# Cross-attention with a feed-forward block: the first half's output remainder behind the turned maxima, and value groups 2 and 3 issued together

## The chip, the cores and the metric

The kernel runs on one core of one Trainium2 chip. The metric is the device time of one execution in microseconds (us): 355.59 us is the median of three runs of the kernel before (355.49 to 355.74).

## What is computed

A block with cross-attention and a feed-forward part, in fp32. The queries come from x (4 batches, 1024 rows, 256 columns), keys and values from a context of 77 rows per batch; there are 16 heads of 16 columns.

```python
q  = layernorm(x, ln_q_g, ln_q_b) @ Wq.T
kv = layernorm(ctx, ln_kv_g, ln_kv_b) @ Wkv.T
attn = softmax(einsum('bhqd,bhkd->bhqk', q, k) * HD ** -0.5)
x = x + (attn @ v) @ Wo.T + bo
x = x + silu(x @ W1.T + b1) @ W2.T + b2
```

## The kernel before

The 4096 query rows are eight chunks of 512 rows, two to a batch, each held as four tiles of 128 rows. Products in fp32r take operands that are split into a rounded part ("hi") and what is left ("lo", the remainder); a product is then three matmuls: hi by hi, hi by lo and lo by hi. ScalarE (ACT) writes most hi parts, VectorE (DVE) subtracts to get the remainders.

The chunks are pipelined by hand. After a prologue, which brings the first two chunks under way with an order of its own, `phases` (L237) runs phases p = 2 to 9. The first four are two turns of a loop with two phases each, the others are written out. Every engine has a `part1` and a `part2`, and the order of the calls in them is the order of the engine's instructions; nothing else plans the work, and engines wait for each other by semaphores alone.

- `part1(core, down, nxt, prev)`: the exponentials and value products of chunk `core` (its softmax core), the down projection of the chunk two before it, and for the chunk one before it (`prev`) the output projection (`project_o`, L1134) and the turning of the result (`turn_x2`, L1147). On TensorE (L1291 to L1305): down tiles 0 and 1, `project_o`, pairs 0 and 1, down tile 2, and so on, then in a loop over j = 1, 2, 3 the pairs 2j and 2j+1, value group j-1 and down tile 4+j.
- `part2(tail, front, up, new_batch)`: the rest of that core (`tail`), the front of the next chunk (`front`: turning and projecting x, scores, row maxima), and the up projection of the previous chunk (`up`). On TensorE (L1320 to L1336): turning of x half 0, value group 3, turning of x half 1, up tiles 0 and 1, the query projection, then up tiles with a tile of scores (`scores`, L1000) between them, and last the turning of the maxima (`turn_max`, L1028).

A phase is called steady here when it has a core and a successor: p = 2 to 6. Phase 7 has a core and no successor (`front` is None).

The two paths around the change:

1. **Maxima.** `find_max` (L711, instruction at L715) reduces the scores of one row tile on VectorE, in two reductions, for the scale of the softmax. When all four tiles are done TensorE turns the maxima into rows (L1032), VectorE copies them out of PSUM (`turned_max`, L721), and the SP queue sends them with eight DMAs (`send_max`, L309) to where the pairs of the next phase read them (`pair_scores`, L1081).
2. **Attention output.** TensorE's value products (`values`, L1118, instruction at L1128) make four groups of four heads each, in column tiles of 32; a group goes to PSUM bank A or B, and VectorE saves it (`save_o`, L780). The SP queue gathers the saved groups (`gather_o`, L264), the row sums are inverted on VectorE (L784) and spread back by DMAs (`rows_of_inv`, `spread_inv`). Then for each half k of the output VectorE scales it (`scale_o`, L789), ScalarE copies its hi part (`scaled_hi`, L629) and VectorE subtracts the remainder (`o_lo`, L808). `project_o` waits for both remainders before its first matmul:

```python
def project_o(c, banks, halves=(0, 1)):
    pe.wait_ge(S["o_lo_ready"], upto(c, KT, KT))
```

On VectorE the two paths share one queue. At the end of a steady `part2` the order before the change is: maxima of tiles 0 and 1, scaling of half 0, maxima of tile 2, remainder of half 0, maxima of tile 3, copy of the turned maxima, scaling of half 1, remainder of half 1, then the split of hidden activations (`split_h`, L765, instructions L771 and L773). The prologue's end (L879 to L888) has the same order for its chunk. At the start of `part2` VectorE saves group 2, does the first remainder of x (`turned_lo`, L702), saves group 3, and does the second remainder of x; the query projection (L990) waits for both.

The value products read the exponentials; a group waits for these lines, where `exp_ready` counts the exponentials of pairs and `o_raw_ready` the saved groups:

```python
if j >= 2:
    pe.wait_ge(S["o_raw_ready"], upto(core, QT, j - 1))
pe.wait_ge(S["exp_ready"], upto(core, NP, 2 * j + 2))
```

Other lines that occur below: L1264 the down projection, L1114 the up projection, L963 all plain turnings, L997 the scores, L563 the exponentials, L822 the residual add behind the down projection.

Of the kernel before, what the change touches and what calls it, by code (L numbers as in the profile page):

```python
# [30 lines left out]
QT = C // P  # L31
KT = D // P
# [38 lines left out]
def build(nc, x, ctx_in, wqT, wkvT, woT, w1T, w2T, params, bo_d, b2_d, out):  # L71
# [4 lines left out]
    with es:  # L76
# [592 lines left out]
        def _(dve):  # L669
# [30 lines left out]
            def turned_lo(c, banks, k):  # L700
                dve.wait_ge(S["xt_hi_ready"], upto(c, KT, k + 1))
                dve.tensor_tensor(xt[1][:, k, :], banks[k], f32(xt[0][:, k, :]), ALU.subtract  # L702
                                  ).then_inc(S["xt_lo_ready"], 1)
# [7 lines left out]
            def find_max(c, q, ts=(0, 1)):  # L711

                for t in ts:
                    dve.wait_ge(S["s_ps"], upto(c, QT * KT, KT * q + t + 1))
                    dve.tensor_reduce(neg_max[:, q, :].rearrange("p (a h) -> p a h", a=2)[:, :, QPT * t:QPT * t + QPT],  # L715
                                      PAIR[t][:, :, 0:HPT // 2 * NK].rearrange("p a (h k) -> p a h k", k=NK),
                                      AX.X, ALU.max, negate=True).then_inc(S["max_ready"], 1)

            def turned_max(c, bank):
                dve.wait_ge(S["mt_ps"], upto(c, 1, 1))  # L720
                dve.tensor_copy(neg_max_t, bank[0:H, :]).then_inc(S["mt_ready"], 1)  # L721
# [54 lines left out]
            def save_o(c, *js):  # L776
                if c is not None:
                    for j in js:
                        dve.wait_ge(S["pv_ps"], upto(c, QT, j + 1))
                        dve.tensor_copy(o_raw[:, j, :], BANK[AB[j % 2]]).then_inc(S["o_raw_ready"], 1)  # L780
# [5 lines left out]
            def scale_o(c, t):  # L786
                dve.wait_ge(o_loaded[t], beyond_first(c, 32, 32))
                dve.wait_ge(inv_loaded[t], beyond_first(c, 16, 16))
                dve.tensor_tensor(o_raw[:, 2 * t, :], packed(c, t), repeated(c, t), ALU.mult  # L789
                                  ).then_inc(S["o_scaled"], 1)  # L790
# [14 lines left out]
            def o_lo(c, k):  # L805

                dve.wait_ge(S["o_hi_ready"], upto(c, KT, k + 1))
                dve.tensor_tensor(xt[1][:, k, :], CD_BANKS[k] if known(c, FIRST) else o_raw[:, 2 * k, :],  # L808
                                  f32(xt[0][:, k, :]), ALU.subtract).then_inc(S["o_lo_ready"], 1)
# [70 lines left out]
            find_max(THIRD, 1)  # L880
            scale_o(SECOND, 0)
            find_max(THIRD, 2)
            o_lo(SECOND, 0)
            find_max(THIRD, 3)
            turned_max(THIRD, TURNED[0])
            scale_o(SECOND, 1)
            o_lo(SECOND, 1)
            split_h(FIRST, 1)  # L888
# [33 lines left out]

            def part2(tail, front, up, new_batch):
                if tail is not None:
                    for k in range(KT):
                        save_o(tail, 2 + k)
                        if front is not None:
                            turned_lo(front, TURNED, k)
                if up is not None:
                    split_h(up, 0)  # L930
                if tail is not None:
                    invert_sums(tail, 1)
                if front is not None:
                    for t in range(KT):
                        queries_lo(front, PROJ, t)
                    find_max(front, 0)
                    find_max(front, 1)
                if tail is not None and front is None:
                    split_h(up, 1)
                if tail is not None:  # L940
                    scale_o(tail, 0)
                if front is not None:
                    find_max(front, 2)
                if tail is not None:
                    o_lo(tail, 0)
                if front is not None:
                    find_max(front, 3)
                    turned_max(front, TURNED[0])
                if tail is not None and front is None:
                    split_h(up, 2)  # L950
                    split_h(up, 3)
                if tail is not None:
                    scale_o(tail, 1)
                    o_lo(tail, 1)
                if up is not None and (tail is None or front is not None):
                    split_h(up, 1)
# [4 lines left out]
        def _(pe):  # L961
# [289 lines left out]
            def part1(core, down, nxt, prev):  # L1251
                late = prev is not None

                def down_tile(f, halves=(0, 1)):

                    for s in halves:
                        if f == 0:

                            pe.wait_ge(S["h_full_ready"], upto(down, FT, FT - 1 + s))
                        if f % 2 == 0:  # L1260
                            pe.wait_ge(S["h_lo_ready"], upto(down, FT // 2, f // 2 + 1))
                        for q in range(2):
                            for n, (a, w) in enumerate(SPLITS):
                                last = pe.matmul(BANK[CD[s]][:, q * D:(q + 1) * D],  # L1264
                                                 h[a][:, f, (2 * s + q) * P:(2 * s + q + 1) * P], w2[w][:, f, :],
                                                 start=(f == 0 and q == 0 and n == 0), stop=(f == FT - 1 and n == 2),
                                                 skip_group_check=True)
                        if f == FT - 1:
                            last.then_inc(S["y_ps"], 1)

                if core is None:

                    for f in range(FT):
                        down_tile(f, (0,))
                    if late:
                        project_o(prev, AB_BANKS)
                    if not late:
                        for q in range(2):
                            for f in range(FT):
                                for n, (a, w) in enumerate(SPLITS):  # L1280
                                    last = pe.matmul(END[q][:, 0:D], h[a][:, f, (2 + q) * P:(3 + q) * P], w2[w][:, f, :],  # L1281
                                                     start=(f == 0 and n == 0), stop=(f == FT - 1 and n == 2))
                            last.then_inc(S["y_quarter_ps"], 1)
                        return
                    for f in range(FT):
                        if f == 3:
                            turn_x2(prev, AB_BANKS)
                        down_tile(f, (1,))
                    return

                down_tile(0)  # L1291
                down_tile(1)
                project_o(prev, AB_BANKS)
                pair_scores(core, 0)
                pair_scores(core, 1)
                down_tile(2)
                turn_x2(prev, AB_BANKS)
                down_tile(3)
                down_tile(4)
                for j in range(1, QT):  # L1300

                    pair_scores(core, 2 * j)
                    pair_scores(core, 2 * j + 1)
                    values(core, j - 1)
                    down_tile(4 + j)  # L1305

            def part2(tail, front, up, new_batch):
                def up_tiles(*fs):
                    for f in fs:
                        if up is not None:  # L1310
                            up_tile(up, f)

                if tail is None:
                    up_tiles(*range(FT))
                    return
                if front is None:
                    values(tail, 3)
                    up_tiles(*range(FT))
                    return
                pe.wait_ge(S["exp_ready"], upto(tail, NP, NP - 1))  # L1320
                turn_x(front, TURNED, 0)
                values(tail, 3)
                pe.wait_ge(S["exp_ready"], upto(tail, NP, NP))
                turn_x(front, TURNED, 1)
                up_tiles(0, 1)
                project_q(front, PROJ)
                up_tiles(2, 3)
                scores(front, 0, new_batch)
                up_tiles(4)
                scores(front, 1, new_batch)  # L1330
                up_tiles(5)
                scores(front, 2, new_batch)
                up_tiles(6)
                scores(front, 3, new_batch)
                up_tiles(7)
                turn_max(front, TURNED[0])  # L1336
# [34 lines left out]
```

## Time and profile before

| | us |
|---|---|
| median of three runs | 355.59 (355.49 to 355.74) |
| profiled execution | 355.79 |
| its span, first to last instruction | 354.0 |
| TensorE matmul (PE) busy | 345.9 |
| TensorE weight load (PEld) busy | 269.5 |
| VectorE (DVE) busy | 240.4 |
| ScalarE (ACT) busy | 177.8 |
| GpSimd (POOL) busy | 77.3 |

The granted TensorE clock was 1.000 over the whole span, which is the upper of its two levels, 2.4 GHz. Times in timelines are microseconds from the first instruction. The ends of matmuls are modelled, so an idle TensorE shows better in the starts of its weight loads (PEld) than in its busy time. In a timeline the bracket at a row's end is the idle time of the engine just before it, and what ended it.

### The profile page before, as it was taken

To read this page: it belongs to the slowest core of one execution; us is meant where nothing else is said; L and a number is where in the kernel's file an instruction comes from. 1 tells how busy PE (TensorE), PEld (TensorE's weight loads), DVE (VectorE), ACT (ScalarE), POOL (GpSimd) and SP (SyncE) were. 2 spreads that over 40 slices of the span, in tenths; PEclk is the share of its full clock that TensorE was granted. 3 is DMA by queue.
4 is the path that set the end of the run, shared out by engine and by line. 5 is a ranking of instruction groups with operands and counts; after the bars stand their busy time and mean duration, and the time that the engine had idled before them with its cause. 6 is when DMAs were issued, how large, how long until landed. Compare 5 with 4: busy or idle time off the path is not lost.

```text
span 354.0 us, 6097 instructions
## 1 busy us (share of the span) xinstructions
PE 345.9 (98%) x2242; PEld 269.5 (76%) x2242; DVE 240.4 (68%) x422; ACT 177.8 (50%) x232; POOL 77.3 (22%) x63
## 2 busy tenths in 40 slices
PE   7979999999999999999999999999999999999997
PEld 7864356889578875879668876789668886789896
DVE  4995668789467885689557884679657872674451
ACT  6568675544564355635464455644555547431320
POOL 7479315200320008100240007200150020002000
PEclk9999999999999999999999999999999999999999
DMA  7760420452038221571127310570226400430101
GB/s 255 318 255 16 166 80 19 121 154 64 20 110 179 67 61 36 125 207 31 48 95 182 76 60 31 124 213 6 76 93 170 92 4 31 119 42 2 59 0 61
DMA packets 24837, 34.23 MB, mean 97 GB/s; under 512 B 5187, under 2 KB 13943, under 8 KB 24559
## 3 DMA queue, kind: packets, MB, share of 16 engines
q1 hardware_dynamic: 23776, 32.56, 31.5%
q10 hardware_dynamic: 1039, 1.37, 1.1%
q8 instruction: 14, 0.23, 0.3%
q14 instruction: 8, 0.07, 0.1%
HBM read 7.93 MB, written 4.19 MB: 34 GB/s over the span
## 4 chain that ended last, share of the span: by engine, by line
PE 93%; DVE 5%; POOL 1%; issue 1%; ACT 0%; POOLq 0%
PE ps L1264 26%; PE ps L1114 24%; PE ps L1128 9%; PE ps L963 8%; PE ps L1141 7%; PE ps L990 5%; PE ps L1081 5%; PE ps L997 5%; DVE neg_max L715 2%; PE ps L1281 2%; PE ps L1032 1%; PE ps L1099 1%; PE ps L1066 1%; POOL rstd L408 0%; DVE xn L697 0%
## 5 line engine op out<-in xcount | busy, mean ns | idle before, releaser
L563 ACT ACTIVATE probs<-ps 77x1024 f32<-77x1024 f32 x64 | 62.4, 1018 | 56.8 <-PE ps L1081 54.9
L1264 PE MATMUL ps<-w_hi,h_hi 128*128 128x256 f32 x240 | 71.2, 297 | 0.2 <-issue 0.2
L623 ACT ACTIVATE h_full<-ps,par 128x512 f32<-128x512 f32 x64 | 43.7, 688 | 52.2 <-PE ps L1114 52.1
L1264 PE MATMUL ps<-w_lo,h_hi 128*128 128x256 f32 x240 | 67.5, 281 | 0.0
L1264 PE MATMUL ps<-w_hi,h_lo 128*128 128x256 f32 x240 | 67.5, 281 | 0.0
L1264 PEld LDWEIGHTS ps<-w_hi,h_hi 128*128 128x128 f32 x240 | 45.1, 188 | 18.6 <-issue 16.7
L715 DVE TENSOR_REDUCE neg_max<-ps 128x8 fp32r<-128x616 f32 x56 | 42.3, 793 | 9.2 <-PE ps L997 9.2
L1264 PEld LDWEIGHTS ps<-w_lo,h_hi 128*128 128x128 f32 x240 | 45.2, 188 | 0.0
L1264 PEld LDWEIGHTS ps<-w_hi,h_lo 128*128 128x128 f32 x240 | 45.2, 188 | 0.0
L1114 PE MATMUL ps<-x2t_hi,w_hi 128*128 128x512 f32 x128 | 40.8, 400 | 0.0
L1114 PE MATMUL ps<-x2t_hi,w_lo 128*128 128x512 f32 x128 | 40.1, 394 | 0.0
L1114 PE MATMUL ps<-x2t_lo,w_hi 128*128 128x512 f32 x128 | 40.1, 394 | 0.0
L773 DVE TENSOR_TENSOR h_lo<-h_full,h_hi 128x1024 fp32r<-128x1024 f32 x32 | 39.2, 1226 | 1.1
L406 POOL TENSOR_TENSOR var_eps<-mv,eps 128x4 f32<-128x4 f32 x8 | 1.6, 203 | 159.1 <-DVE mv L691 159.1
L771 DVE CAST h_hi<-h_full 128x1024 fp32r<-128x1024 f32 x32 | 22.0, 689 | 20.1 <-ACT h_full L623 20.1
L1128 PE MATMUL ps<-probs,v_ones 77*32 77x512 f32 x256 | 33.9, 604 | 0.0
L472 POOL TENSOR_TENSOR x<-x,b_row 128x1024 f32<-128x1024 f32 x8 | 19.5, 2436 | 61.9 <-PE ps L963 61.9
L1114 PEld LDWEIGHTS ps<-x2t_hi,w_lo 128*128 128x128 f32 x128 | 24.1, 188 | 5.6
L1114 PEld LDWEIGHTS ps<-x2t_lo,w_hi 128*128 128x128 f32 x128 | 24.1, 188 | 5.6
L997 PEld LDWEIGHTS ps<-k_diag,qt_hi 128*128 128x128 f32 x128 | 21.4, 188 | 8.7 <-DVE neg_max L832 4.2
L997 PE MATMUL ps<-k_diag,qt_hi 128*128 128x308 f32 x128 | 27.1, 319 | 0.8 <-DVE neg_max L715 0.6
L780 DVE COPY o_raw<-ps 128x512 f32<-128x512 f32 x30 | 20.0, 670 | 11.3 <-PE ps L1128 11.3
(114 smaller groups left out, 534.1 us busy)
## 6 DMA issues: line engine op xcount, KB each, us to landing
q_stack<-qt_hi SPq DMA_DIRECT2D x32, 256.0 KB, 2.4
x<-in_x SPq DMA_DIRECT2D x8, 512.0 KB, 3.4
q_stack<-qt_lo SPq DMA_DIRECT2D x16, 256.0 KB, 4.9
out<-x SPq DMA_DIRECT2D x7, 512.0 KB, 2.8
h_full<-o_raw SPq DMA_DIRECT2D x14, 128.0 KB, 2.6
h_full<-max_inv SPq DMA_DIRECT2D x7, 256.0 KB, 4.3
h_lo<-o_raw SPq DMA_DIRECT2D x12, 128.0 KB, 2.6
h_lo<-max_inv SPq DMA_DIRECT2D x6, 256.0 KB, 5.0
```

Of the source, the lines that this page charges most:

```text
L563: act.activation(probs[0:NK, g % PTR, :, :], PAIR[g % 2][0:NK], ACT.Exp, scale=SCALE).then_inc(S["exp_ready"], 1)
L623: act.activation(h_full[:, f, :], BANK[CD[f % 2]], ACT.Silu, bias=par[:, B1 + f:B1 + f + 1]).then_inc(S["h_full_ready"], 1)
L715: dve.tensor_reduce(neg_max[:, q, :].rearrange("p (a h) -> p a h", a=2)[:, :, QPT * t:QPT * t + QPT], PAIR[t][:, :, 0:HPT // 2 * NK].rearr ...
L771: dve.tensor_copy(h[0][:, t, :], h_full[:, t, :]).then_inc(S["h_hi_ready"], 1)
L773: dve.tensor_tensor(h[1][:, t, :], h_full[:, t, :], f32(h[0][:, t, :]), ALU.subtract).then_inc(S["h_lo_ready"], 1)
L780: dve.tensor_copy(o_raw[:, j, :], BANK[AB[j % 2]]).then_inc(S["o_raw_ready"], 1)
L963: return pe.transpose(dst, src, f32(ident[0:n, 0:n]))
L997: return pe.matmul(bank[:, 0:HPT // 2 * NK], qt[0][:, t, q * P:(q + 1) * P], k_diag[:, t, HPT // 2 * a:HPT // 2 * (a + 1), :], start=True, ...
L1114: last = pe.matmul(BANK[CD[f % 2]], w1[w][:, k, f * P:(f + 1) * P], x2t[a][:, k, :], start=(n == 0 and k == 0), stop=(n == 2 and k == KT - 1))
L1128: last = pe.matmul(BANK[AB[j % 2]][32 * n:32 * n + 32, :], v_ones[:, 4 * j + n, :, :].rearrange("k d e -> k (d e)"), probs[0:NK, (2 * j + ...
L1141: last = pe.matmul(banks[s][:, q * D:(q + 1) * D], xt[a][:, k, (2 * s + q) * P:(2 * s + q + 1) * P], wo[w][:, k, :], start=(m == 0), stop= ...
L1264: last = pe.matmul(BANK[CD[s]][:, q * D:(q + 1) * D], h[a][:, f, (2 * s + q) * P:(2 * s + q + 1) * P], w2[w][:, f, :], start=(f == 0 and q ...
```

## The change

On VectorE, at the end of each steady `part2` and at the end of the prologue, the remainder of output half 0 goes from its place between the maxima of tiles 2 and 3 to a place behind the copy of the turned maxima, in front of the scaling of half 1. At the start of `part2` the saves of groups 2 and 3 stand together between the two remainders of x. On TensorE, value group 2 is no longer issued in `part1` between pair 7 and down tile 7, but in `part2` directly in front of group 3: in a steady phase behind the turning of x half 0, in phase 7 at the beginning of `part2`. No instruction is added or taken away.

```diff
--- before.py
+++ after.py
@@ -880,9 +880,9 @@
             find_max(THIRD, 1)
             scale_o(SECOND, 0)
             find_max(THIRD, 2)
-            o_lo(SECOND, 0)
             find_max(THIRD, 3)
             turned_max(THIRD, TURNED[0])
+            o_lo(SECOND, 0)
             scale_o(SECOND, 1)
             o_lo(SECOND, 1)
             split_h(FIRST, 1)
@@ -922,10 +922,12 @@
 
             def part2(tail, front, up, new_batch):
                 if tail is not None:
-                    for k in range(KT):
-                        save_o(tail, 2 + k)
-                        if front is not None:
-                            turned_lo(front, TURNED, k)
+                    if front is not None:
+                        turned_lo(front, TURNED, 0)
+                    save_o(tail, 2)
+                    save_o(tail, 3)
+                    if front is not None:
+                        turned_lo(front, TURNED, 1)
                 if up is not None:
                     split_h(up, 0)
                 if tail is not None:
@@ -941,11 +943,10 @@
                     scale_o(tail, 0)
                 if front is not None:
                     find_max(front, 2)
+                    find_max(front, 3)
+                    turned_max(front, TURNED[0])
                 if tail is not None:
                     o_lo(tail, 0)
-                if front is not None:
-                    find_max(front, 3)
-                    turned_max(front, TURNED[0])
                 if tail is not None and front is None:
                     split_h(up, 2)
                     split_h(up, 3)
@@ -1301,7 +1302,8 @@
 
                     pair_scores(core, 2 * j)
                     pair_scores(core, 2 * j + 1)
-                    values(core, j - 1)
+                    if j < QT - 1:
+                        values(core, j - 1)
                     down_tile(4 + j)
 
             def part2(tail, front, up, new_batch):
@@ -1314,11 +1316,13 @@
                     up_tiles(*range(FT))
                     return
                 if front is None:
+                    values(tail, 2)
                     values(tail, 3)
                     up_tiles(*range(FT))
                     return
                 pe.wait_ge(S["exp_ready"], upto(tail, NP, NP - 1))
                 turn_x(front, TURNED, 0)
+                values(tail, 2)
                 values(tail, 3)
                 pe.wait_ge(S["exp_ready"], upto(tail, NP, NP))
                 turn_x(front, TURNED, 1)
```

## Rows read from the trace of the kernel before

**Rows 1.** The page: busy time, share and instructions of engines; chain by engine.

```profile
PE 345.9 (98%) x2242; PEld 269.5 (76%) x2242; DVE 240.4 (68%) x422; ACT 177.8 (50%) x232; POOL 77.3 (22%) x63
...
PE 93%; DVE 5%; POOL 1%; issue 1%; ACT 0%; POOLq 0%
```

**Rows 2.** Timeline, fifth steady phase's end: start us, us, engine, line, work, xcount [idle before].

```profile
272.44 0.70 PEld L997 LDWEIGHTS ps<-k_diag,qt_hi 128*128 128x128 f32 x4
...
273.15 1.50 DVE L715 TENSOR_REDUCE neg_max<-ps 128x8 fp32r<-128x616 f32 x2 [0.45 <-PE ps L997]
...
276.36 0.71 PEld L997 LDWEIGHTS ps<-k_diag,qt_hi 128*128 128x128 f32 x4
276.58 0.68 DVE L808 TENSOR_TENSOR xt_lo<-o_raw,xt_hi 128x512 fp32r<-128x512 f32 x1
...
277.18 1.50 DVE L715 TENSOR_REDUCE neg_max<-ps 128x8 fp32r<-128x616 f32 x2
...
278.74 0.22 PEld L1032 LDWEIGHTS ps<-ident,neg_max 128*16 128x16 f32 x4 [0.46 <-DVE neg_max L715]
...
279.19 0.68 DVE L721 CAST max_inv<-ps 16x512 fp32r<-16x512 f32 x1 [0.50 <-PE ps L1032]
...
279.79 0.67 DVE L789 TENSOR_TENSOR o_raw<-h_lo 128x512 f32<-128x512 f32 x1
...
280.50 0.64 ACT L629 ACTIVATE xt_hi<-o_raw 128x512 fp32r<-128x512 f32 x1 [1.07 <-DVE o_raw L789]
...
281.17 0.69 DVE L808 TENSOR_TENSOR xt_lo<-o_raw,xt_hi 128x512 fp32r<-128x512 f32 x1 [0.70 <-ACT xt_hi L629]
...
281.91 0.30 PEld L1141 LDWEIGHTS ps<-wo_hi,xt_hi 128*128 128x128 f32 x2
```

**Rows 3.** Timeline of weight loads: turning and first projection, prologue's end and third steady end.

```profile
77.35 0.22 PEld L1032 LDWEIGHTS ps<-ident,neg_max 128*16 128x16 f32 x4 [0.48 <-DVE neg_max L715]
...
80.52 0.30 PEld L1141 LDWEIGHTS ps<-wo_hi,xt_hi 128*128 128x128 f32 x2
...
157.76 0.22 PEld L1032 LDWEIGHTS ps<-ident,neg_max 128*16 128x16 f32 x4 [0.47 <-DVE neg_max L715]
...
161.21 0.31 PEld L1141 LDWEIGHTS ps<-wo_hi,xt_hi 128*128 128x128 f32 x2
```

**Rows 4.** Timeline of weight loads around value groups 2 and 3, fifth steady phase.

```profile
257.79 0.16 PEld L1128 LDWEIGHTS ps<-probs,v_ones 77*32 77x32 f32 x8 [0.41 <-issue]
258.78 0.19 PEld L1264 LDWEIGHTS ps<-w_hi,h_hi 128*128 128x128 f32 x1 [0.84 <-issue]
...
260.21 0.46 PEld L963 LDWEIGHTS ps<-ident,xn 128*128 128x128 f32 x4
260.84 0.16 PEld L1128 LDWEIGHTS ps<-probs,v_ones 77*32 77x32 f32 x8 [0.17 <-issue]
261.84 0.42 PEld L963 LDWEIGHTS ps<-ident,xn 128*128 128x128 f32 x4 [0.84 <-issue]
```

**Rows 5.** Timeline of weight loads: groups 2 and 3 together in the prologue.

```profile
57.96 0.16 PEld L1128 LDWEIGHTS ps<-probs,v_ones 77*32 77x32 f32 x8 [0.16 <-issue]
58.42 0.13 PEld L1128 LDWEIGHTS ps<-probs,v_ones 77*32 77x32 f32 x4 [0.30 <-issue]
58.85 0.13 PEld L1128 LDWEIGHTS ps<-probs,v_ones 77*32 77x32 f32 x4 [0.30 <-issue]
59.82 0.30 PEld L1114 LDWEIGHTS ps<-x2t_hi,w_hi 128*128 128x128 f32 x2 [0.84 <-issue]
```

**Rows 6.** Timeline, same phase: last exponentials, save of group 2, second remainder, projection.

```profile
257.67 1.93 ACT L563 ACTIVATE probs<-ps 77x1024 f32<-77x1024 f32 x2 [1.30 <-PE ps L1081]
...
261.65 0.62 DVE L780 COPY o_raw<-ps 128x512 f32<-128x512 f32 x1
...
263.39 0.67 DVE L702 TENSOR_TENSOR xt_lo<-ps,xt_hi 128x512 fp32r<-128x512 f32 x1
...
264.89 0.42 PEld L990 LDWEIGHTS ps<-xt_hi,wq_hi 128*128 128x128 f32 x2
```

**Rows 7.** After phase 7: timeline of DVE; then the chain of waits, TensorE.

```profile
318.25 0.69 DVE L808 TENSOR_TENSOR xt_lo<-o_raw,xt_hi 128x512 fp32r<-128x512 f32 x1 [0.70 <-ACT xt_hi L629]
...
319.09 3.03 PE ps L1141 x24
```

## The prediction

> **What bounds the kernel now.** I read the busy shares and the chain that ended last first. TensorE is busy for 98% of the span and holds 93% of the chain [rows 1]: five nearly equal phases follow each other, and time is won or lost only where TensorE's own sequence gets shorter or where it waits. So I went to the timeline of one phase end, all engines, and followed each wait, and then to the weight loads of TensorE alone around the value groups. "Phase end" below means the stretch from turning the maxima (L1032) to the output projection (L1141); there are six with the edited vector order, one behind the prologue and five behind steady phases.
>
> What the reader is to see at a phase end [rows 2]: the last scores load at 276.36, the vector engine then does the remainder of the first output half (L808, 276.58), then the last maxima (277.18). TensorE sits idle 0.46 us for these maxima, turns them at 278.74, and VectorE copies them at 279.19 after 0.50 us of idleness of its own. Behind that copy stands a serial chain: scaling of the second half 279.79, ScalarE's copy 280.50, the remainder 281.17, and the first projection load at 281.91. The remainder ends at 281.17 + 0.69 = 281.86; the projection starts 0.05 later. **It is the remainder that releases it**, so at this phase end the chain behind the copy already is TensorE's path.
>
> **Part one: the first half's remainder goes behind the copy of the maxima.** Removed in front of the last maxima: one instruction. Its price is the pitch, not the duration: 277.18 - 276.58 = 0.60, and the next one on the other side 279.79 - 279.19 = 0.60; I take 0.61, since the duration of 0.68 or 0.69 overlaps its successor [rows 2].
> What this gives. The last maxima need their scores. In the undelayed case the scores are loaded at 272.44 and the reduction starts at 273.15, after 0.71 [rows 2]. From 276.36 the same 0.71 is 277.07, so the maxima, now at 277.18, can start 0.11 earlier, and the turning with them (TensorE was idle 0.46 there, so it can take all of it). Ends for this gain: 0, and 0.46, all of that idle time; I take 0.11, which comes from the row.
> What it costs. The remainder now waits behind the copy, which waits for TensorE's turning; behind the remainder on VectorE's queue stand scaling, second remainder and the split of the hidden activations. The chain from turning to projection is 281.91 - 278.74 = 3.17 now, as it is behind the prologue, 80.52 - 77.35 = 3.17 [rows 3]. With one more pitch it is 3.78. Turning comes 0.11 earlier, so the projection starts 0.61 - 0.11 = **0.50 later** at such an end. The third steady phase's end is looser: 161.21 - 157.76 = 3.45 [rows 3], TensorE itself being 0.28 later there; it loses 3.78 - 3.45 - 0.11 = 0.22. Five ends of 0.50 and one of 0.22 make 2.72 us. I assign 0.50 to all five although I show two of them here; their pattern is the same.
> Does anything downstream give it back? VectorE runs on without a gap from the remainder into the splits and the residual add, and each of these moves by the same 0.50 as TensorE, so their waiters meet them as before. The eight DMAs with maxima that the SP queue sends after the copy start 0.11 earlier; the first pairs, which need them, come after the projection and so only later. The moved remainder issues no DMA, and nothing of POOL's queue is passed. I cost all this at nothing; if one of these meetings had been hidden, the price is under the 0.50 already counted.
>
> **Part two: value groups 2 and 3 together.** Group 2 now sits between the last pairs and the last down tile, group 3 between the two turnings of x [rows 4]. From group 2 to the next load is 258.78 - 257.79 = 0.99, from group 3 261.84 - 260.84 = 1.00. In the prologue the same two groups are already issued together: 57.96 to 59.82, 1.86 us [rows 5]. So a phase saves 0.99 + 1.00 - 1.86 = 0.13; six phases (five steady ones, and the one without a successor) save **0.78**. Ends: nothing, and 1.00 a phase (the second group for free). I take 0.13, since it is the same pair of instructions.
> Whether the pair finds its inputs: the down tile goes 0.99 earlier, so the first turning stands at 260.21 - 0.99 = 259.22 and the pair at 259.85. All exponentials end at 257.67 + 1.93 = 259.60 [rows 6]; the pair fits by a quarter of a microsecond. Saving group 2 now comes after the first remainder of x. It was at 261.65, since VectorE's preceding work held it [rows 6]; the last residual add starts about 0.99 earlier with the down tile, so the save lands near 261.2 even with one 0.6 instruction put ahead of it. Hence the SP queue's gathers of groups 2 and 3, the inverse rows and spreads behind them come no later. The second remainder of x, behind both saves, was at 263.39 and its reader, the query projection, at 264.89 [rows 6]: 0.8 us of cover after its end, which I charge nothing; without that cover one 0.6 us instruction would fall on TensorE per phase. The vector order of the two saves is therefore free.
> In the phase without a successor the group moves behind the last down tile. Its output chain ends with a remainder at 318.25, over at 318.94, against a projection at 319.09 [rows 7], cover of 0.15. The save of group 2 was held by the residual add there too, and that add comes earlier, so I charge nothing.
>
> **The sum.** 2.72 - 0.78 = +1.94 us. The profiled execution took 355.79 us, of which the span is 354.0 and 1.79 lies around it; it gives 357.73. It stands 0.20 above the median of 355.59, so against that median the forecast is 355.59 + 1.94 = **357.5 us**. A measurement of this kernel can tell about 0.2%, 0.7 us, from no change. With unknowns at their ends: ends cost 0.61 - 0.46 = 0.15 five times and nothing the sixth, with 0.78 saved, 355.6; or a full duration of 0.69 six times less 0.28 once, with nothing gained, 359.5.
>
> **The rivals.**
> (a) *The wait is half hidden.* If the slack of the third phase end (0.28) were there at all ends, each would lose 0.22: 6 x 0.22 - 0.78 = +0.54, 356.1, no change that can be told. For it: that one end. Against: at two ends of two the projection follows the remainder by 0.05 to 0.1. Chance 0.10.
> (b) *The wait does not bite, so faster.* Place: the first projection load. It decides if the down tiles ahead of it would cover 0.61 more; then only gains are left, 6 x 0.11 + 0.78 = 1.44, 354.2. Against: the same 0.05. Chance 0.05.
> (c) *The merge removes a whole emptying of the array, so faster.* The weight loader is idle 0.84 us after each value group before a full-array load [rows 4]. If that were all emptying, and merging took one away per phase, 6 x 0.84 = 5.04 would go and the result be 355.59 + 2.72 - 5.04 = 353.3. Against it, the pair issued together takes 1.86, not 1.99 - 0.84 = 1.15 [rows 5]: most of the 0.84 is the streaming of the group itself. Chance 0.05. The Trainium skill, "TensorEngine Tiling (Array Packing)", section "Tiling Modes", says that a change of tiling mode drains TensorE; by that rule the merge, which saves one change to the narrow tiles and one back, is worth having. The trace agrees only as far as 0.13 us a phase.
> (d) *Nothing is gained on either side.* The maxima start no earlier (scores later than I think) and the pair costs as much as two groups: 5 x 0.61 + 0.33 = 3.38, 359.0. For it: a reduction could be held by its predecessor. Chance 0.08.
>
> **How the numbers follow.** The forecast has 0.72, with 356.6 to 358.3 as its own spread. Slower by over 0.2%: 0.72 + 0.08 = 0.80. Within 0.2%: (a), 0.10. Faster: (b) and (c), 0.10. The range leaves out (b), (c) and (d), 0.18 together: 355.9, just below (a), to 358.4.
>
> **What would show it.** In the profile of the changed kernel: last maxima without an output remainder ahead of them, TensorE's idle time at the turning 0.1 shorter; after the copy of the maxima two VectorE instructions before ScalarE's second copy; the first projection load 3.78 after the turning at all six ends, with TensorE idle up to 0.6 ahead of it; sixteen value loads in one run, 1.86 long. The forecast is wrong if that distance stays near 3.2, or the idle time ahead of the projection turns up elsewhere as a saving.

## The result, and the profile after

The changed kernel takes 357.17 us (median of nine runs, 356.84 to 357.49) against 355.59 us before (nine runs, 355.49 to 357.17). The ratio is 1.0035 with a 95% interval of 1.0026 to 1.0043: slower by 1.24 us, with 0.9 and 1.5 as the interval's ends. The medians are 1.58 apart, the means 1.16: three of the nine runs before took 356.38 to 357.17, so the ratio over all runs is the better figure. The profiled execution took 356.92 us, with a span of 355.1.

The timeline of the changed kernel at the fifth steady phase's end, all engines, rows as in [rows 2] (lines of TensorE's program have moved by one here, and by a few in the experiments: L1033 is the turning, L1142 the projection):

```profile
277.46 0.70 PEld L998 LDWEIGHTS ps<-k_diag,qt_hi 128*128 128x128 f32 x4
...
278.16 1.51 DVE L715 TENSOR_REDUCE neg_max<-ps 128x8 fp32r<-128x616 f32 x2 [0.38 <-PE ps L998]
...
279.72 0.22 PEld L1033 LDWEIGHTS ps<-ident,neg_max 128*16 128x16 f32 x4 [0.35 <-DVE neg_max L715]
...
280.18 0.68 DVE L721 CAST max_inv<-ps 16x512 fp32r<-16x512 f32 x1 [0.51 <-PE ps L1033]
...
280.78 0.67 DVE L808 TENSOR_TENSOR xt_lo<-o_raw,xt_hi 128x512 fp32r<-128x512 f32 x1
...
281.38 0.67 DVE L789 TENSOR_TENSOR o_raw<-h_lo 128x512 f32<-128x512 f32 x1
...
282.09 0.63 ACT L629 ACTIVATE xt_hi<-o_raw 128x512 fp32r<-128x512 f32 x1 [1.55 <-DVE o_raw L789]
...
282.75 0.69 DVE L808 TENSOR_TENSOR xt_lo<-o_raw,xt_hi 128x512 fp32r<-128x512 f32 x1 [0.70 <-ACT xt_hi L629]
...
283.50 0.30 PEld L1142 LDWEIGHTS ps<-wo_hi,xt_hi 128*128 128x128 f32 x2 [0.64 <-DVE xt_lo L808]
```

The last maxima now wait for their scores (0.38, "PE ps L998") and no longer for a remainder, and TensorE's idle time ahead of the turning has gone from 0.46 to 0.35. Behind the copy at 280.18 stand two instructions instead of one before ScalarE gets its input, and the projection starts 283.50 - 279.72 = 3.78 after the turning, 3.17 before. Its row has a bracket that [rows 2] did not have: TensorE waits for the remainder, by name. The list of waits of TensorE's weight loads has this as a new entry, six times:

```profile
PEld ps L1142 <- DVE xt_lo L808: 3.3, 6, 0.6
PEld ps L1033 <- DVE neg_max L715: 2.1, 6, 0.4
```

The second line, the wait ahead of the turnings, was 2.8 us before, six times. The six distances from turning to projection are 3.77, 3.78, 3.77, 3.78, 3.76 and 3.78.

The value groups, timeline of TensorE's weight loads in the same phase, against [rows 4]:

```profile
258.42 0.21 PEld L1082 LDWEIGHTS ps<-q_stack,k_stack 64*77 64x77 f32 x4
259.04 0.19 PEld L1265 LDWEIGHTS ps<-w_hi,h_hi 128*128 128x128 f32 x1 [0.41 <-issue]
...
260.47 0.46 PEld L964 LDWEIGHTS ps<-ident,xn 128*128 128x128 f32 x4
261.10 0.16 PEld L1129 LDWEIGHTS ps<-probs,v_ones 77*32 77x32 f32 x8 [0.17 <-issue]
261.56 0.13 PEld L1129 LDWEIGHTS ps<-probs,v_ones 77*32 77x32 f32 x4 [0.30 <-issue]
261.98 0.13 PEld L1129 LDWEIGHTS ps<-probs,v_ones 77*32 77x32 f32 x4 [0.30 <-issue]
262.95 0.42 PEld L964 LDWEIGHTS ps<-ident,xn 128*128 128x128 f32 x4 [0.84 <-issue]
```

The pair takes 262.95 - 261.10 = 1.85 (1.86 in the prologue, [rows 5]), and ends with one idle time of 0.84 instead of two.

### The profile page after: what moved, and what is told of

It reads as the page before. It is cut to its first block, busy times and chain, and to the rows that moved or that the text cites. A ratio compares the mean times of both kernels' runs of the same rounds, so it can differ in the third digit from the quotient of the medians.

```text
span 355.1 us, 6097 instructions
## 1 busy us (share of the span) xinstructions
PE 345.3 (97%) x2242; PEld 270.2 (76%) x2242; DVE 241.8 (68%) x422; ACT 178.0 (50%) x232; POOL 77.4 (22%) x63
## 4 chain that ended last, share of the span: by engine, by line
PE 90%; DVE 6%; issue 1%; POOL 1%; ACT 1%; DVEq 0%; POOLq 0%
PE ps L1115 25%; PE ps L1265 21%; PE ps L1129 9%; PE ps L964 7%; PE ps L1142 7%; PE ps L991 5%; PE ps L998 5%; PE ps L1082 5%; DVE xt_lo L808 2%; PE ps L1282 2%; DVE neg_max L715 1%; ACT xt_hi L629 1%; DVE o_raw L789 1%; PE ps L1033 1%; PE ps L1100 1%
## 5 line engine op out<-in xcount | busy, mean ns | idle before, releaser
L1129 PE MATMUL ps<-probs,v_ones 77*32 77x512 f32 x256 | 32.6, 602 | 0.0
L998 PEld LDWEIGHTS ps<-k_diag,qt_hi 128*128 128x128 f32 x128 | 21.4, 188 | 8.7 <-DVE neg_max L832 4.2
L998 PE MATMUL ps<-k_diag,qt_hi 128*128 128x308 f32 x128 | 27.1, 319 | 0.8 <-DVE neg_max L715 0.6
```

Of the source, the lines that this page charges most:

```text
L998: return pe.matmul(bank[:, 0:HPT // 2 * NK], qt[0][:, t, q * P:(q + 1) * P], k_diag[:, t, HPT // 2 * a:HPT // 2 * (a + 1), :], start=True, ...
L1129: last = pe.matmul(BANK[AB[j % 2]][32 * n:32 * n + 32, :], v_ones[:, 4 * j + n, :, :].rearrange("k d e -> k (d e)"), probs[0:NK, (2 * j + ...
```

## The experiments

Each kernel was timed in turn with the kernel before on one chip. The start of a program shifts its whole timeline by some tenths from one profile to the next. The turning of the second chunk's maxima, ahead of every edited instruction, stands before and after at (timelines of weight loads):

```profile
43.67 0.22 PEld L1032 LDWEIGHTS ps<-ident,neg_max 128*16 128x16 f32 x4 [0.40 <-DVE neg_max L832]
```

```profile
43.43 0.22 PEld L1033 LDWEIGHTS ps<-ident,neg_max 128*16 128x16 f32 x4 [0.40 <-DVE neg_max L832]
```

So beside the ratio I give the time from that turning to the end of the span, "rest" below: 354.0 - 43.67 = 310.33 before, 355.1 - 43.43 = 311.67 after, +1.34. It comes from one profiled execution of each kernel, and spans have one decimal, so a few hundredths mean nothing: the kernel before and that of experiment 5, which are alike up to the sixth turning, take 235.07 and 235.11 to it.

The edits are shown for the phases, with "..." where lines are left out; the same edit is made at the prologue's end in experiments 1, 2, 3, 6 and 7. "End" is short for phase end: the first is behind the prologue, the other five behind the steady phases.

**1. The groups alone.** The changed kernel with VectorE's old order of the maxima:

```diff
                     find_max(front, 2)
-                    find_max(front, 3)
-                    turned_max(front, TURNED[0])
                 if tail is not None:
                     o_lo(tail, 0)
+                if front is not None:
+                    find_max(front, 3)
+                    turned_max(front, TURNED[0])
```

> The changed kernel with the first half's remainder back in front of the last maxima, in the prologue and in the phases; groups 2 and 3 stay together and the saves keep their new order. Theory (the remainder behind the copy lengthens the path from turning to projection): that path is 3.17 again, six phases save 0.16 each and the last phase some 0.35 more, so 354.3 us, 1.3 below the kernel before. Rival (the later groups and saves cost the time, the moved remainder is free): 357 us or more, as with the whole change.

Measured: 354.34 us, ratio 0.9963 (0.9950 to 0.9977). Turning to projection is 3.16 to 3.18, at the third end 3.44 (3.45 before). The first and the last of these turnings and the last projection (weight loads):

```profile
77.12 0.22 PEld L1034 LDWEIGHTS ps<-ident,neg_max 128*16 128x16 f32 x4 [0.46 <-DVE neg_max L715]
...
277.64 0.22 PEld L1034 LDWEIGHTS ps<-ident,neg_max 128*16 128x16 f32 x4 [0.48 <-DVE neg_max L715]
...
280.81 0.30 PEld L1143 LDWEIGHTS ps<-wo_hi,xt_hi 128*128 128x128 f32 x2
```

The rest is 352.4 - 43.46 = 308.94, that is 1.39 less than before. The groups alone make the kernel faster, so the loss of the whole change is not theirs, and the rival falls.

**2. The move alone.** The kernel before with the remainder behind the copy, in the phases and at the prologue's end:

```diff
                     find_max(front, 2)
+                    find_max(front, 3)
+                    turned_max(front, TURNED[0])
                 if tail is not None:
                     o_lo(tail, 0)
-                if front is not None:
-                    find_max(front, 3)
-                    turned_max(front, TURNED[0])
```

> The kernel before with the remainder's move alone, groups 2 and 3 apart and the saves in the old order. Theory: five phase ends lose 0.50 and one 0.21, 2.7 together, so 358.3 us, with 3.78 from turning to projection. Rival (the move is free and gives only the 0.11 at each turning): 355.0 us.

Measured: 358.33 us, ratio 1.0080 (1.0066 to 1.0093). The rest is 356.3 - 43.38 = 312.92, 2.59 more than before, where 2.7 was expected. The two parts nearly add up: 2.59 - 1.39 = 1.20, against 1.34 with both. One of its six ends, the third (timeline of weight loads):

```profile
158.33 0.22 PEld L1031 LDWEIGHTS ps<-ident,neg_max 128*16 128x16 f32 x4 [0.36 <-DVE neg_max L715]
...
162.11 0.30 PEld L1140 LDWEIGHTS ps<-wo_hi,xt_hi 128*128 128x128 f32 x2 [0.26 <-DVE xt_lo L808]
```

Here too the distance is 3.78, but with only 0.26 of idle time, where other ends show up to 0.68: at this end TensorE is itself late, so it loses less, as the prediction had it.

**3. A double dose.** The changed kernel with one more subtraction of the same shape, whose output nothing reads:

```diff
                     turned_max(front, TURNED[0])
+                    o_lo_again(tail, 0)
                 if tail is not None:
                     o_lo(tail, 0)
```

> The changed kernel with a second subtraction of the same shape behind the copy of the maxima, ahead of the first half's remainder; it writes a row of saved groups that nothing reads any more. Theory: every end is longer by one pitch, 3.78 + 0.61 = 4.39 from turning to projection, so 6 x 0.61 = 3.7 more than the changed kernel, 360.8 us. Rival (VectorE is not on the path there): 357.2 us as the changed kernel.

Measured: 360.61 us, ratio 1.0141 (1.0126 to 1.0157). The rest is 358.7 - 43.44 = 315.26, 3.59 more than the changed kernel, so 0.60 for each of six instructions. The timeline of its last such end:

```profile
282.77 0.22 PEld L1041 LDWEIGHTS ps<-ident,neg_max 128*16 128x16 f32 x4 [0.36 <-DVE neg_max L716]
...
287.14 0.30 PEld L1150 LDWEIGHTS ps<-wo_hi,xt_hi 128*128 128x128 f32 x2 [1.27 <-DVE xt_lo L809]
```

4.37 from turning to projection, and 1.27 idle where the changed kernel has 0.64. All six ends are at 4.37 or 4.38, so TensorE pays for the added instruction in full at each, the third included.

**4. The old order of the saves.** The changed kernel with `save_o` and `turned_lo` alternating:

```diff
-                    if front is not None:
-                        turned_lo(front, TURNED, 0)
-                    save_o(tail, 2)
-                    save_o(tail, 3)
-                    if front is not None:
-                        turned_lo(front, TURNED, 1)
+                    for k in range(KT):
+                        save_o(tail, 2 + k)
+                        if front is not None:
+                            turned_lo(front, TURNED, k)
```

> The changed kernel with the saves of groups 2 and 3 and the remainders of x alternating as before. Theory (the order of the saves is free, the query projection has 0.8 us of cover): 357.2 us as the changed kernel, within 0.3. Rival (the new order of the saves is a part of the loss or of the gain): more than 0.5 us away from it.

Measured: 356.91 us, ratio 1.0035 (1.0021 to 1.0048), the ratio of the changed kernel; the rest is 355.6 - 44.00 = 311.60 against 311.67. The order of the saves costs nothing that either figure can tell.

**5. The last phase alone.** The kernel before with groups 2 and 3 together in phase 7 only:

```diff
-                    values(core, j - 1)
+                    if j < QT - 1 or nxt is not None:
+                        values(core, j - 1)
...
                 if front is None:
+                    values(tail, 2)
                     values(tail, 3)
```

> The kernel before with groups 2 and 3 together in the last core phase alone, nothing else changed. Theory (the residual add and the inversion come forward there, so the spread of the inverse sums lands before VectorE asks for it): 0.16 for the pair and 0.35 for waits of the output chain that go, so 355.1 us, with no DMA wait ahead of the scaling of half 0. Rival (the tail's gain has another cause): 355.4 us and that wait still there.

Measured: 355.62 us against 355.67, ratio 0.9998 (0.9989 to 1.0007). The interval reaches from 0.4 us faster to 0.2 slower: no change lies in it, the theory's half microsecond just outside. The timed runs do not bear the theory out; the traces do. Before, around the first down tile behind the last long row of up tiles (DVE, then two weight loads of TensorE, the second that of the projection):

```profile
311.14 0.69 DVE L789 TENSOR_TENSOR o_raw<-h_full 128x512 f32<-128x512 f32 x1 [0.92 <-DMA h_full<-max_inv]
```

```profile
313.13 0.19 PEld L1264 LDWEIGHTS ps<-w_hi,h_hi 128*128 128x128 f32 x1 [0.48 <-ACT h_full L623]
...
319.00 0.30 PEld L1141 LDWEIGHTS ps<-wo_hi,xt_hi 128*128 128x128 f32 x2
```

The same three instructions in experiment 5:

```profile
309.77 0.69 DVE L789 TENSOR_TENSOR o_raw<-h_full 128x512 f32<-128x512 f32 x1
```

```profile
312.26 0.19 PEld L1264 LDWEIGHTS ps<-w_hi,h_hi 128*128 128x128 f32 x1
...
318.13 0.31 PEld L1141 LDWEIGHTS ps<-wo_hi,xt_hi 128*128 128x128 f32 x2
```

Before, VectorE waited 0.92 for the DMA with the spread inverse sums; ScalarE's hi copy stood behind that, the last activations behind the copy, and TensorE waited 0.48 for them. Both waits are gone. The projection no longer starts right behind its remainder (319.00 against 318.94 before) but 0.57 behind it, in line with the down tiles. The rest is 353.2 - 43.37 = 309.83, 0.50 less than before. The other profiles agree: from the sixth end's projection to the end of the span it takes 72.09 before and 72.05 in experiment 2, the only two with the groups apart in phase 7 and with that DMA wait, and 71.56 to 71.61 in the seven others. So every profile has the gain of half a microsecond, and the device time of this kernel does not show it; why is open.

**6. The remainder in VectorE's gap.** The changed kernel with the remainder behind the last maxima, in front of the copy:

```diff
                     find_max(front, 3)
-                    turned_max(front, TURNED[0])
                 if tail is not None:
                     o_lo(tail, 0)
+                if front is not None:
+                    turned_max(front, TURNED[0])
```

> The changed kernel with the first half's remainder between the last maxima and the copy of the turned maxima, where VectorE idles 0.5 us. Theory: the maxima keep their 0.11, the copy comes at most 0.05 later than its turning allows, so turning to projection is 3.22 and the kernel takes 353.9 us. Rival (the groups are what costs): 357 us.

Measured: 354.40 us, ratio 0.9964 (0.9950 to 0.9978). That is 0.5 above its expected 353.9, and by time it cannot be told from experiment 1. The rest, 352.1 - 43.78 = 308.32, is 0.62 less than there, close to six times the 0.11 that the maxima come earlier. Its timeline:

```profile
277.19 0.68 DVE L808 TENSOR_TENSOR xt_lo<-o_raw,xt_hi 128x512 fp32r<-128x512 f32 x1
277.32 0.22 PEld L1034 LDWEIGHTS ps<-ident,neg_max 128*16 128x16 f32 x4 [0.35 <-DVE neg_max L715]
277.78 0.67 DVE L721 CAST max_inv<-ps 16x512 fp32r<-16x512 f32 x1
...
280.50 0.30 PEld L1143 LDWEIGHTS ps<-wo_hi,xt_hi 128*128 128x128 f32 x2
```

The remainder fills the gap in which VectorE waits for the turning; the copy follows the turning by 0.46, as it did with the gap empty. The projection is at 3.18.

**7. The copy last.** Also the scaling of the second half in front of the copy:

```diff
                     find_max(front, 3)
-                    turned_max(front, TURNED[0])
                 if tail is not None:
                     o_lo(tail, 0)
+                if front is not None:
+                    scale_o(tail, 1)
+                    turned_max(front, TURNED[0])
...
                 if tail is not None:
-                    scale_o(tail, 1)
+                    if front is None:
+                        scale_o(tail, 1)
                     o_lo(tail, 1)
```

> As before, but the scaling of the second half also goes in front of the copy, which then comes behind both. The eight DMAs with maxima start about 0.65 later than in the changed kernel. Theory: the second remainder no longer decides, the projection starts when the down tiles are through, 3.03 to 3.05 after the turning, and the kernel takes 353.2 us. Rival (the maxima's DMAs are late next): the first pairs wait behind the projection, and it takes 354 us or more.

Measured: 353.75 us, ratio 0.9948 (0.9935 to 0.9962), the lowest median here, below both kernels of this study. The rest is 351.4 - 43.48 = 307.92. Its timeline:

```profile
276.73 0.22 PEld L1036 LDWEIGHTS ps<-ident,neg_max 128*16 128x16 f32 x4 [0.35 <-DVE neg_max L715]
277.19 0.68 DVE L789 TENSOR_TENSOR o_raw<-h_lo 128x512 f32<-128x512 f32 x1
277.79 0.67 DVE L721 CAST max_inv<-ps 16x512 fp32r<-16x512 f32 x1
277.91 0.63 ACT L629 ACTIVATE xt_hi<-o_raw 128x512 fp32r<-128x512 f32 x1 [0.36 <-DVE o_raw L789]
278.49 4.25 SPq L309 DMA_DIRECT2D q_stack<-max_inv  x8
...
278.57 0.69 DVE L808 TENSOR_TENSOR xt_lo<-o_raw,xt_hi 128x512 fp32r<-128x512 f32 x1
...
279.79 0.31 PEld L1145 LDWEIGHTS ps<-wo_hi,xt_hi 128*128 128x128 f32 x2
```

The copy now runs while ScalarE works on the second half, so VectorE's idle 0.70 between scaling and remainder is gone. The remainder is over at 279.26, and the projection starts at 279.79, half a microsecond later: the down tiles decide. Over the six ends the distance is 3.02 to 3.15, and 3.45 at the third. The DMAs of the maxima leave later after the turning and hold up nobody: the first pairs follow the projection's first load by 282.87 - 279.79 = 3.08, and by 284.99 - 281.91 = 3.08 before.

```profile
282.87 0.21 PEld L1085 LDWEIGHTS ps<-q_stack,k_stack 64*77 64x77 f32 x4
```

By the median it is 0.5 above its expected 353.2. The profiled execution took 353.23, and by the rest it is 2.41 below the kernel before, where 2.4 was expected. The other runs left no profile, so where their half microsecond lies is not shown.

## Why the prediction was right, and where its sizes were off

- **The sign and the mechanism** held: the chain behind the copy is TensorE's path, and one pitch more on it is paid at every end. Experiments 1, 2 and 3 separate it from the groups and give it a dose. The predicted distance of 3.78 is met at all six ends within 0.02.
- **The price of a pitch**, 0.61, measured 0.60 in the double dose; taking the pitch and not the duration of 0.68 was right. **The gain at the maxima**, 0.11, measured 0.46 - 0.35 = 0.11. The sum of the ends was put at 2.72 and measured 2.59 with the move alone.
- **The third end** lost less, as forecast: its distance grew by 3.77 - 3.45 = 0.32, and the other five by 0.58 to 0.61. Its idle time ahead of the projection is 0.25 in the changed kernel against 0.64 at its neighbours. Rival (a), that all ends are like this, falls by the other five. It is the end of the second steady phase; [rows 3] and the prediction call it the third steady one.
- **The pair of groups** was under-sized: 0.13 a phase. In experiment 1 the five phases from the first turning to the last take 277.64 - 77.12 = 200.52 against 278.74 - 77.35 = 201.39, so 0.17 each. The pair itself accounts for 0.99 + 1.00 - 1.85 = 0.14; where the other 0.03 go was not tried. Rival (c), a whole emptying of 0.84, is refuted by the same numbers: with a whole 0.84 gone the pair would have taken 1.15, and it took 1.85.
- **The step that was wrong in size** is the one on the phase without a successor: "so I charge nothing". I looked at the output chain's last member alone and took the 0.15 from its end to the first matmul for cover; the projection's weight load starts at 319.00, only 0.06 behind it, so TensorE was waiting there. And I did not read the DMA wait further up that chain. The residual add and the inversion come forward there, so the spread of the inverse sums lands in time, and two waits of TensorE go (experiment 5). In the changed kernel the stretch from the sixth turning to the end of the span grew by 0.12, (355.1 - 279.72) - (354.0 - 278.74), where 0.61 - 0.13 = 0.48 was forecast: 0.36 of a gain that the sum lacked.
- **The balance.** By the rest, +1.34 instead of +1.94. The miss is 0.36 in the last phases, 5 x 0.04 = 0.20 for the pairs of the steady phases, and a few hundredths. The 1.24 of the timed runs agrees with 1.34, and their 0.9 to 1.5 leaves the 1.94 out. The forecast of 357.5 was high by these terms; that the measured median is only 0.3 below it is in part luck, since the medians are further apart than the ratio says.
- **The cover of the query projection** and the free order of the saves held (experiment 4): no new wait of the query projection for its remainder appears in the changed kernel.

## What to carry to other kernels

When an instruction is moved past another on an in-order queue, look at what stands behind both: here, taking 0.11 us from the wait ahead of the turning put 0.6 us into a serial chain across three engines that had no slack. An idle gap on the queue, in front of an instruction that waits for another engine, took the work for nothing (experiment 6), and the order with the instruction last whose result was needed latest, the copy of the maxima, had the lowest median (experiment 7). A start 0.05 to 0.15 us after its releaser ended was not cover here but a wait: follow such a chain to the first DMA before costing an edit there at nothing.

## What was not expected

- Issuing the groups later in phase 7 made the output chain of that phase come earlier: the residual adds and the inversion no longer stood behind the down tile that group 2 had delayed, and a DMA wait of 0.92 us went.
- The looser third end comes from TensorE, not from VectorE: its first down tile there has 0.38 us of idle time for which the profile names no releaser ("issue"). It is at the turn from one loop pass to the next. Experiments 2 and 5 show 0.25 of the same kind at the fifth end, where the loop ends; the cause was not tried. Before (weight loads):

```profile
158.37 0.19 PEld L1264 LDWEIGHTS ps<-w_hi,h_hi 128*128 128x128 f32 x1 [0.38 <-issue]
```

- The start of the program varies more (43.37 to 44.00 for the same turning in the profiles of nine kernels) than several of the effects measured here. Two kernels that differ by 0.6 us behind that point (experiments 1 and 6) had medians 0.06 apart.
